# One run of four PV groups per quad behind score unit 5, in place of two runs behind units 3 and 7

**Profiler page.** The page is one execution under the profiler, slowest core; times in us unless marked ns, Lnnn a source line. Parts: engine busy times, 40 slices in busy tenths (PEclk is TensorE's granted clock), DMA queues, the critical chain, the costliest instruction groups (busy, mean ns, idle before and its releaser), DMA issues.

```text
span 434.4 us, 7318 instructions
## 1 busy us (share of the span) xinstructions
PE 295.0 (68%) x2023; PEld 213.5 (49%) x2023; DVE 236.6 (54%) x958; ACT 195.8 (45%) x451; POOL 201.5 (46%) x266
## 2 busy tenths in 40 slices
PE   0507689999898898988986853038969778876000
PEld 0305366755565655655553432017858778765000
DVE  3407867896679556777751132882533343332472
ACT  1403355686556755567566513014543454443441
POOL 9600033773315513155424533216787777774142
PEclk9958989999999789999999885557998999999555
DMA  2761245113588116111000000001111121131711
GB/s 75 111 136 25 50 114 165 53 52 91 161 240 241 51 28 194 52 48 51 28 2 3 0 24 3 24 0 49 50 33 54 50 52 53 51 57 36 193 48 49
DMA packets 29496, 30.39 MB, mean 70 GB/s; under 512 B 4355, under 2 KB 20274, under 8 KB 29458
## 3 DMA queue, kind: packets, MB, share of 16 engines
q1 hardware_dynamic: 26962, 24.82, 21.4%
q0 software_dynamic: 2496, 5.12, 4.6%
HBM read 17.66 MB, written 10.94 MB: 66 GB/s over the span
## 4 chain that ended last, share of the span: by engine, by line
PE 44%; DVE 16%; issue 9%; POOL 9%; ACT 8%; SPq 7%; DMA 5%; ACTq 0%; POOLq 0%; DVEq 0%
PE S L900 7%; PE O L724 7%; PE X L890 7%; PE S L707 6%; PE X L689 6%; DVE junk L1166 3%; POOL y_rows L591 2%; ACT probs L1078 2%; PE M L734 2%; POOL probs L586 2%; ACT probs L1032 1%; DMA probs<-h_rows,take_from 1%; SPq L325 1%; PE M L764 1%; DMA qx<-probs 1%
## 5 line engine op out<-in xcount | busy, mean ns | idle before, releaser
L1166 DVE CUSTOM_DVE_ANT_0 junk<-X,mask 128x512 f32<-128x512 f32 (+3 forms) x256 | 113.2, 487 | 52.7 <-PE X L689 52.3
L1032 ACT ACTIVATE probs<-S 128x512 f32<-128x512 f32 x160 | 89.2, 604 | 58.1 <-PE S L707 58.1
L465 POOL TENSOR_SCALAR_AFFINE_SELECT probs<-probs 128x512 f32<-128x512 f32 (+1 forms) x80 | 43.8, 551 | 141.0 <-ACT probs L1032 140.8
L689 PE MATMUL X<-kx,qx 126*128 126x512 f32 (+3 forms) x256 | 74.3, 346 | 22.2 <-DMA qx<-probs 13.6
L707 PE MATMUL S<-qx,kx 128*128 128x512 f32 (+3 forms) x256 | 78.5, 374 | 5.1 <-ACT probs L1032 4.9
L1078 ACT ACTIVATE probs<-X,cols 128x128 f32<-128x128 f32 x156 | 44.7, 371 | 53.3 <-PE X L890 53.3
L689 PEld LDWEIGHTS X<-kx,qx 126*128 126x128 f32 x256 | 48.5, 199 | 34.5 <-DVE maxes L1166 16.5
L707 PEld LDWEIGHTS S<-qx,kx 128*128 128x128 f32 x256 | 43.0, 197 | 23.7 <-ACT probs L1032 10.8
L900 PE MATMUL S<-w2s,probs 128*128 x312 | 44.5, 287 | 9.9 <-ACT probs L1078 8.4
L586 POOL DMA_INDIRECT probs<-h_rows,take_from x39 | 37.9, 972 | 25.4 <-DVE put_to L1387 13.8
L591 POOL DMA_INDIRECT y_rows<-probs,put_to x39 | 38.9, 998 | 14.8 <-issue 8.6
(11 more groups left out here) (222 smaller groups left out, 374.6 us busy)
## 6 DMA issues: line engine op xcount, KB each, us to landing
kx<-k_rows SPq DMA_DIRECT2D x12, 256.0 KB, 2.7
qx<-q_rows SPq DMA_DIRECT2D x48, 64.0 KB, 2.4
q_rows<-q_out SPq DMA_DIRECT2D x9, 256.0 KB, 3.0
k_rows<-k_out SPq DMA_DIRECT2D x9, 256.0 KB, 3.0
w1s<-in_L_ffn_w SPq DMA_DIRECT2D x2, 1024.0 KB, 5.8
w2s<-in_L_ffn_w SPq DMA_DIRECT2D x4, 512.0 KB, 7.6
v_pad<-y_rows SPq DMA_DIRECT2D x8, 256.0 KB, 4.9
xs<-in_L_attn_x SPq DMA_DIRECT2D x4, 256.0 KB, 3.4
```

The source lines that it names most:

```text
L465: pool.affine_select(out=v, in_=v, compare_op=ALU.is_ge, fill=0.0, base=0, pattern=pattern, channel_multiplier=-1).then_inc(masked, 1)
L689: mm = pe.matmul(X[:, f % 3, col:col + P * (tile + 1)], qx[0:MAX_ROW, r, head, tile * P:(tile + 1) * P], kx[0:MAX_ROW, r, 0:P * (tile + 1) ...
L1032: act.activation(probs[:, g % 2, u * 512:(u + 1) * 512], S[:, (NU * g + u) % 3], ACT.Exp, scale=SCALE).then_inc(exps, 1)
L1166: dve.tensor_tensor_reduce(out=junk[:, k % 2, 0:width], in0=X[:, f % 3, col:col + width], in1=mask[:, T - width:T], scale=1.0, scalar=LOWE ...
```

**Old kernel.**

| what | value |
| --- | --- |
| median of 3 runs | 437.01 us (433.86 to 438.83) |
| the profiled execution, its span | 436.09 us, 434.4 us |
| PE busy | 295.0 us (68%) |
| DVE, ACT, POOL busy | 236.6, 195.8, 201.5 us |
| PE in 80 to 100 us | 19.58 of 20 us |
| PE in 140 to 160 us, granted clock | 18.37 of 20 us, 0.74 |
| ACT exponential of one unit, L1032 | 604 ns, x160 |
| PV matmuls, L724 | x512, 44.6 us busy |

**Task.**

```python
x = L0_attn_x                              # (4, 512, 128)
h = _layernorm(x, axis=-1) * (1 + ca) + sa
q, k, v = (split_heads(h @ W + b_) ...)    # 16 heads of 8
att = jnp.einsum('bhtd,bhsd->bhts', q, k) * (1.0 / math.sqrt(Dh))
att = jax.nn.softmax(jnp.where(causal[None, None], att, -jnp.inf), axis=-1)
o = jnp.einsum('bhts,bhsd->bhtd', att, v)
x = x + ga * _layer_norm_of(o @ Wo + bo)
h = _layernorm(x, axis=-1) * (1 + cb) + sb
x = x + gb * _L0_ffn_ref(h, ...)           # top 2 of 8 experts, gelu
```

**Modification.** PV of quad g - 1 was issued two groups behind unit 3 and two behind unit 7 of quad g. Now all four groups are issued behind unit 5. The order of the groups, their operands and their waits stay as they are; so does all that the other engines are given. The run for the last quad, behind the loop, is not touched.

```diff
                     if g + 2 < G:
                         for f in FILL_AT[u]:
                             fill(g + 2, f)
-                    if g > 0 and u in (3, 7):
-                        values(g - 1, u // 2 - 1)
-                        values(g - 1, u // 2)
+                    if g > 0 and u == 5:
+                        for n in range(TT):
+                            values(g - 1, n)
                     use_of_M(g, u)
```

**Outcome.** The kernel now needs 4.1% more time.

| kernel | median us | runs |
| --- | --- | --- |
| before, beside the changed kernel | 435.91 (433.86 to 438.83) | 4 |
| changed | 454.51 (452.15 to 455.57) | 4 |

The change makes the kernel slower: the ratio is 1.041, with a 95% interval of 1.034 to 1.049. The profiled executions have spans of 434.4 and 452.6 us, and the whole difference lies in the attention loop. The first fence is the timeline of ScalarE at the loop's last copy of O, of the kernel before, the second of the changed kernel (columns as in the earlier trace rows).

What follows compares the result with a forecast made beforehand. The prediction took TensorE to bound the attention loop. Its terms, 2.7 - 1.9 + 1.0 + 0.5 + 0.7 = +3.0 us on 437.0, gave 440.0 us, range 434.5 to 445.

Steps and rivals of the forecast that it cites:

- only waits that PV covers or uncovers change: Attention loop: no instruction is removed; 1.71 us of PV leaves unit 3 and 0.86 us leaves unit 7 for unit 5.
- 1.3 us uncovered behind unit 3 in three second quads, net +0.9 each: Sequences 1 to 3: head transposes wait 1.3 us for the split row maximum, 0.4 us given back behind unit 7; +2.7 us.
- no other quad loses anything at unit 3: Behind unit 3, the forecast counted uncovered waits only in the second quads of sequences 1 to 3, and none elsewhere.
- the K projection gains 1.9 us: Behind unit 6 in two quads: PV ahead of it takes away its wait for the low half of Q, -1.9 us.
- fourth quads lose 1.0 us more in waits, half in quad 7 and half in quad 11: Transposes behind unit 7 wait longer as ScalarE's chain starts about 0.5 us later; about +1 us in two quads.
- a slower clock, +0.5 us: Transposes behind unit 7 took 1.53 us against 0.66 elsewhere, read as a slower granted clock; more waiting adds about +0.5 us.
- the last two quads starve ScalarE, +0.7 us: Last two quads, without fills: one 2.57 us run outlasts ScalarE's some 1.2 us of exponentials in hand; +0.7 us.
- TensorE is busy for 17 to 19 of every 20 us: Attention loop: TensorE bounds it, waiting mostly for small steps of VectorE or ScalarE.
- The strongest case against the forecast: Behind unit 3: VectorE delivers the maximum 1.3 us sooner, the first wait vanishes, covered ones remain; 434 us, no separate chance.

**Why the prediction was wrong.**

The prediction was 440.0 us (434.5 to 445), and the changed kernel took 454.5. Its direction was right, its size was off by a factor of six (+3.0 us forecast, +18.6 us measured).

**The main cause.** At two places of each quad TensorE comes to need results that VectorE, GpSimd and ScalarE are still working on: the split row maximum, banks X freed of their maxima, the second norm. The PV groups behind units 3 and 7 were the work that TensorE had while they went on. One run behind unit 5 leaves both places bare. TensorE's idle time in the loop rose by 13.7 us (23.8 to 37.5 us), and its busy time by 4.7 us with the same matmuls, as the granted clock fell from 0.95 to 0.92. Both places count: with only the first two groups taken away from unit 3 the kernel took 444.45 us against 435.84, with only the last two moved from 7 to 5 it took 443.85 against 435.07, and 8.6 and 8.8 us make up nearly the 18.6. Neither kernel has a long run, so these losses don't come from the length of a run. With all four groups behind unit 3 the loss was 10.3 us: the last two groups cost about the same wherever they go when they leave unit 7. And when 24.6 us of PV work was done once more behind unit 3 of the changed kernel, 10.2 us of TensorE's idle time went away.

**Step: "only waits that PV covers or uncovers change".** Right as a sentence. It failed in the list of them: a table of waits has only those that are left over, not the covered ones. For each place it has to be followed what TensorE asks for next and when the other engine delivers it. The forecast did so for three quads at unit 3 and two at unit 7, and took the rest as zero.

**Step: 1.3 us uncovered behind unit 3 in three second quads, net +0.9 each.** The wait came out as said, 1.30, 1.29 and 1.29 us. The 0.4 us that the forecast took off, as half of the second wait would go away, did not come: the 0.79 us left the transposes of unit 5 and stood in full at unit 7. Measured from the fill of unit 3 to the transposes of unit 7, such a quad lost 1.16 us (7.07 to 8.23).

**The step that failed most: no other quad loses anything at unit 3.** Behind units 3 and 4 the timeline has eleven waits that the kernel before does not have, 10.9 us in all, in ten of the quads 1 to 13. Three of them were the forecast's own. The other eight, 7.0 us, were put at nothing, without a reason: projections of Q, the output projection and the modulation rows behind unit 4 (0.74 to 1.23 us each), and fills of unit 4 in quads 2 and 3 (0.59 and 1.05 us). A user of bank M behind unit 4 waits for the same split maximum as one behind unit 3, and one unit between them, about 0.6 us of TensorE, does not cover a split that ends 1.3 us or more too late. For fills, VectorE takes 0.77 us for each of the widest maxima. TensorE issues such a unit in less, and three banks of PSUM hold the difference only for a short time.

**Step: the K projection gains 1.9 us.** It did: its wait went from 2.9 us over three quads to 0.9 us, which is quad 0, where there is no PV.

**Step: fourth quads lose 1.0 us more in waits, half in quad 7 and half in quad 11.** The wait for the second norm rose by 0.9 us in quad 7 (0.94 to 1.85) and not at all in quad 11 (0.33 and 0.34), so the size was right and its place half right. Not seen at all were the last fills of a quad, behind unit 9: in two third quads one of them waits 1.34 us, where the kernel before waited 0.51 us at a fill of unit 8, and in quads 4, 8 and 12 they wait 0.62, 0.62 and 0.44 us where before they did not. With two waits of 0.29 us that are gone, that is +2.8 us. In the third quads VectorE stands idle for 1.18 us waiting for a 1.02 us power function on GpSimd, with the row maxima behind it in its stream. With the row maxima halved, so that VectorE had less to do, this wait was 1.54 us: it is latency. The Trainium skill says in "PSUM — Partial Sum Buffer", section "Engine vs sequencer instructions", that the queues of ScalarE, VectorE and GpSimd are strictly first in, first out. The trace agrees: two fills had ended by 140.16 us and their banks were ready to be read, but the maxima started 0.12 us behind the start of the shift that had waited (141.60 and 141.72 us).

**Step: a slower clock, +0.5 us.** The sign that it was read from was no sign of the clock. The transposes of the second norm took 1.53 us against 0.66 us for the head transposes because each of the four waits for its own piece from ScalarE, which takes 1.63 us for the four: in quad 11, at a granted clock of 1.00, they took 1.39 us. The term was also mis-sized. Busy time rose by 4.7 us, although a merged run is the shorter one (2.36 us against 1.71 + 0.86). Quads 5 and 9 of the changed kernel have the same instructions; both windows go from one copy of O to the next:

```profile
113.39:128.57 15.18, 11.42 (x90) 7.98 (x89) 9.64 (x44) 6.71 (x13) 4.30 (x7) 1.00 0.56 183
172.67:189.46 16.79, 13.04 (x90) 8.64 (x89) 9.64 (x44) 6.73 (x14) 4.30 (x7) 0.90 0.31 95
```

The second has a granted clock of 0.90, takes 1.61 us longer and has 1.62 us more of PE busy time. Before, the same two quads took 13.34 and 13.33 us, both at 1.00. So added waits can cost more than their own length. The Trainium skill says in "TensorE: Matmul & The Clock Gate", section "What's actually happening", that the clock is throttled by default and set by how busy the engine has lately been. Over the whole loop the traces agree in direction: more idle time, a lower clock. But quads 5 and 9 have the same waits, and only one lost its clock, and filling 10.2 us of idle time behind unit 3 did not bring it back (0.93), so which waits lower it stays open. The clock also differs between executions of one kernel: over the whole program it was 0.868 to 0.897 in 14 of the kernel before and 0.858 to 0.870 in four of the changed one, so 4.7 us is what one pair of executions shows.

**Step: the last two quads starve ScalarE, +0.7 us.** From the copy of O in quad 13 to the last one it took 28.6 us before and 31.7 us after, +3.1 us. Of this stretch, before and after:

```profile
223.80:252.40 28.60, 21.97 (x154) 10.92 (x154) 4.96 (x28) 16.74 (x35) 14.26 (x18) 0.88 0.02 6
```

```profile
239.10:270.80 31.70, 24.19 (x154) 13.03 (x154) 5.39 (x29) 16.83 (x35) 14.26 (x18) 0.78 0.03 9
```

With the same 154 matmul records TensorE is busy for 2.2 us more, at a granted clock of 0.78 in place of 0.88, and idle for 0.9 us more (7.5 and 6.6 us). The starving came, and near the forecast size: in quad 15 ScalarE waits 4.19 us for scores behind the PV run, where it waited 2.85, its pieces of the second norm come behind that exponential, and TensorE's transposes wait 0.87 us for them. What the term missed is the clock, the other 2.2 us. That TensorE is busy for 17 to 19 of every 20 us did not hold here either: from 220 to 240 us of the kernel before it was 15.3.

**The other side.** The strongest case against the forecast was that VectorE, freed of the PV ahead of it, would deliver the split maximum 1.3 us earlier and so take away the wait. It did not: the split ended 1.64 us behind the start of unit 3's fill in quad 5 of the changed kernel, and 1.64 us behind it in quad 9 of the kernel before. The split comes right behind the fourth wide maximum, whose fill TensorE had issued ahead of PV in both kernels.

**What to carry to other kernels.**

In a loop of one in-order stream whose waits look small, filler work is part of the synchronisation: before moving a block, ask at its old place what TensorE would want next and when its producer ends, in every kind of iteration and not only in the one whose rows are at hand. A table of waits shows the waits left over and none of those that are covered; the latter are found by setting the producer's end time beside the consumer's start less the block. Independent work is best cut up and put where the handoffs are, and a test for it is cheap: double the block at its old place and see how much of it is free.

**What the runs showed that was not expected.**

The granted clock of TensorE fell to its lower level (1.2 GHz) within quad 9 of the changed kernel, where TensorE's longest single wait is 1.3 us. Two-microsecond windows of it:

```profile
176.00:178.00 2.00, 1.17 (x7) 0.66 (x7) 1.35 (x5) 1.09 (x2) 0.41 (x1) 1.00 0.87 273
178.00:180.00 2.00, 0.71 (x4) 0.27 (x4) 1.58 (x6) 0.60 (x1) 0.92 (x2) 1.00 0.44 148
180.00:182.00 2.00, 2.00 (x12) 1.95 (x12) 0.78 (x5) 0.74 (x2) 0.72 (x1) 0.71 0.42 124
182.00:184.00 2.00, 2.00 (x14) 0.51 (x16) 1.14 (x6) 0.46 (x1) 0.64 (x1) 0.50 0.01 3
```

TensorE was busy for 1.17 and 0.71 of 2 us ahead of the fall, each time with waits for the small steps in between, and then worked through four full microseconds from 180 us on, the last two of them at half clock. Quad 5 has the same waits, and TensorE was busy for 1.58, 0.75 and 1.38 of 2 us from 116 to 122 us; there the clock stayed at 1.00. So these rows give no rule for when it falls.

The merged run of PV is itself cheaper than its two parts: at full clock 2.36 us for the 32 matmuls of a quad against 1.71 and 0.86 us. That is 0.21 us a quad, or some 3 us over 15 quads (an estimate), and it is inside the 18.6 us of loss.
